# A fourth row slot for the symmetry test during the second product

### What is the reference?

```python
def adjacent_mat(adj):
    adj = adj + jnp.eye(adj.shape[0], dtype=adj.dtype)
    deg = jnp.sum(adj, axis=1)
    dinv = jnp.where(deg > 0, deg ** (-0.5), 0.0).astype(adj.dtype)
    return dinv[:, None] * adj * dinv[None, :]
...
adj = adjacent_mat((A_c + A_c.T) * 0.5)
y = Coefficient2 @ adj          # Coefficient2 and A are both adj
y = y @ x
...
x = _layernorm(x + _L0_gnn_ref(x, adj, adj), axis=-1)
x = _layernorm(x + _L1_gnn_ref(x, adj, ...), axis=-1)
x = _layernorm(x + _L2_gnn_ref(x, adj, ...), axis=-1)
x = _layernorm(x + _L3_gnn_ref(x, adj, ...), axis=-1)
```

### What does the change do?

A fourth slot is laid over tiles 10 to 13 of `pair_a`, whose old content is dead once the first product has ended. Load 24 (the turned rows of unit 4) is the first to use it and waits for the end of the first product; from then on the loads go round four slots, each waiting for the load four before it in that order. The comparisons read their rows from the slots so numbered. Nothing that is computed changes.

```diff
@@ -40,6 +40,7 @@
 
 
 SLOTS = 3
+SPARE_FROM, SPARE_TILES = 8, (10, 14)
 MISS = 1e-11
 LONE = 0.005
 FAR = 4096.0
@@ -203,6 +204,7 @@
     x = carve(0, [T, D], FP32)
     x3 = carve(0, [T, 2, D], FP16)
     stage = [carve(32768 + 8192 * s, [N], FP32) for s in range(SLOTS)]
+    stage.append(pair_a[:, SPARE_TILES[0]:SPARE_TILES[1]].rearrange("p k h d -> p (k h d)").bitcast(FP32))
     wraw = pair_b[:, T - K4:T].rearrange("p k h d -> p (k h d)").bitcast(FP32).rearrange("p (k d) -> p k d", d=D)
     hbuf = [carve(57344 + 2048 * b, [D], FP32) for b in range(2)]
     qbuf, sbuf = carve(61440, [D], FP32), carve(63488, [D], FP32)
@@ -280,11 +282,25 @@
     total, part_total, inv, early_scale, last_scale = (a_diag[:, OWN * i:OWN * (i + 1)] for i in range(5))
     good_rows, top_good = wstats[:, T + 1:T + 2], wstats[:, T + 2:T + 4]
 
+    CHECK = T
+    SPARE = CHECK + SPARE_FROM
+
+    def slot(n):
+
+        if n < SPARE:
+            return n % SLOTS
+        if n == SPARE:
+            return SLOTS
+        return slot(n - SLOTS - 1)
+
+    def slot_before(n):
+
+        return n - SLOTS if n < SPARE else n - SLOTS - 1
+
     def landed(n):
 
-        return 16 * sum(1 if i < T else len(CHECK_UNITS[(i - T) // 2]) for i in range(n % SLOTS, n + 1, SLOTS))
-
-    CHECK = T
+        return 16 * sum(1 if i < T else len(CHECK_UNITS[(i - T) // 2]) for i in range(n + 1) if slot(i) == slot(n))
+
     LOADS = CHECK + 2 * len(CHECK_UNITS)
     FIRST_UNITS = len(CHECKS_FIRST)
     unit_of = {i: u for u, unit in enumerate(CHECK_UNITS) for i in unit}
@@ -293,7 +309,7 @@
 
         u = unit_of[i]
         at = i * P if i == CHECK_UNITS[u][0] else 0
-        return stage[(CHECK + 2 * u + plain) % SLOTS][:, at:at + N - i * P]
+        return stage[slot(CHECK + 2 * u + plain)][:, at:at + N - i * P]
 
     def turned_slot(i):
         return slot_part(i, 0)
@@ -356,10 +372,12 @@
         def _(sp):
             jump_ahead(sp)
             for n in range(LOADS):
-                if n >= SLOTS:
-                    for name, value in slot_free(n - SLOTS):
+                if n == SPARE:
+                    sp.wait_ge(S("p1_done"), T)
+                elif n >= SLOTS:
+                    for name, value in slot_free(slot_before(n)):
                         sp.wait_ge(S(name), value)
-                arrived = S(f"rows_in{n % SLOTS}")
+                arrived = S(f"rows_in{slot(n)}")
                 if n < T:
                     sp.dma_start(stage[n % SLOTS], a["adj"][n * P:(n + 1) * P, :]).then_inc(arrived, 16)
                     sp.dma_start(x[:, n, :], a["x"][n * P:(n + 1) * P, :]).then_inc(S(f"x_in{n % 8}"), 16)
@@ -809,7 +827,7 @@
             def symmetric(i):
 
                 for n in (CHECK + 2 * unit_of[i], CHECK + 2 * unit_of[i] + 1):
-                    dve.wait_ge(S(f"rows_in{n % SLOTS}"), landed(n))
+                    dve.wait_ge(S(f"rows_in{slot(n)}"), landed(n))
                 dve.scalar_tensor_tensor(turned_slot(i), turned_slot(i), 1.0, plain_slot(i), ALU.mult, ALU.not_equal,
                                          accum_out=asym[:, i:i + 1]).then_inc(S("asym"), 1)
```

### What does the profiler show before the change?

The page is one execution under the profiler, slowest core; times in us unless marked ns, Lnnn a source line. Parts: engine busy times, 40 slices in busy tenths (PEclk is TensorE's granted clock), DMA queues, the critical chain, the costliest instruction groups (busy, mean ns, idle before and its releaser), DMA issues.

```text
span 383.1 us, 5402 instructions; the slowest of 8 cores (379.5 to 383.1 us)
## 1 busy us (share of the span) xinstructions
PE 356.7 (93%) x2022; PEld 174.9 (46%) x2022; DVE 273.2 (71%) x542; ACT 168.4 (44%) x226; POOL 68.3 (18%) x139
## 2 busy tenths in 40 slices
PE   0899999999999999899999999999987999999894
PEld 0434344444444444344444454554535675555441
DVE  1876664589977559698987877884467673777874
ACT  2466656542145505575544564222443424254440
POOL 4322222400000022021211130002142222001001
PEclk9999999999999999999999999999998999999998
DMA  7999999970144634956554205042745513000001
GB/s 200 282 321 336 335 341 336 333 257 0 33 134 135 212 85 124 258 145 173 137 168 151 70 27 166 28 137 78 179 163 183 199 54 137 29 1 2 0 3 56
DMA packets 16205, 57.54 MB, mean 150 GB/s; under 512 B 2201, under 2 KB 2993, under 8 KB 12978
## 3 DMA queue, kind: packets, MB, share of 16 engines
q1 hardware_dynamic: 12242, 45.11, 38.0%
q0 software_dynamic: 1344, 7.87, 6.0%
q10 hardware_dynamic: 2592, 4.21, 2.9%
HBM read 52.45 MB, written 4.73 MB: 149 GB/s over the span
## 4 chain that ended last, share of the span: by engine, by line
PE 61%; DVE 11%; DMA 10%; ACT 8%; POOL 5%; issue 4%; SPq 0%; ACTq 0%; POOLq 0%; DVEq 0%
PE psum L1309 33%; PE psum L1409 11%; DMA arena<-in_adj 8%; ACT big L519 5%; PE psum L1342 3%; DMA scal<-in_scalars 2%; PE psum L1459 2%; PE psum L1290 2%; PE psum L1594 1%; PE psum L1522 1%; PE psum L1469 1%; POOL small L443 1%; PE psum L1493 1%; PE psum L1426 1%; DVE big L721 1%
## 5 line engine op out<-in xcount | busy, mean ns | idle before, releaser
L1309 PE MATMUL psum<-big 128*128 128x512 f16 x744 | 165.4, 379 | 0.0
L1309 PEld LDWEIGHTS psum<-big 128*128 128x128 f16 x744 | 71.9, 98 | 83.1
L1409 PE MATMUL psum<-big 128*128 128x512 f16 x256 | 58.7, 379 | 0.4 <-DVE arena L1044 0.4
L1290 PE MATMUL psum<-big 128*128 128x512 f16 x210 | 47.9, 380 | 2.0 <-DVE big L735 1.9
L1409 PEld LDWEIGHTS psum<-big 128*128 128x128 f16 x256 | 24.2, 98 | 26.7 <-DVE arena L1044 0.9
L1290 PEld LDWEIGHTS psum<-big 128*128 128x128 f16 x210 | 19.4, 98 | 30.0 <-DVE big L735 8.5
L567 ACT ACTIVATE arena<-psum,small 128x512 f32<-128x512 f32 x16 | 11.0, 689 | 46.2 <-PE psum L1342 46.2
L456 POOL TENSOR_SCALAR small<-small 128x1 f32<-128x1 f32 x16 | 8.8, 553 | 121.6 <-DVE small L864 121.6
L519 ACT ACTIVATE big<-arena 128x2048 f32<-128x2048 f32 x15 | 28.5, 1898 | 0.1
L735 DVE SCALAR_TENSOR_TENSOR big<-arena,small,big 128x512 f16<-128x512 f32 x16 | 12.0, 750 | 21.7 <-ACT big L525 21.7
L531 ACT ACTIVATE big<-arena,small 128x512 f16<-128x512 f32 x16 | 11.4, 721 | 34.4 <-DVE arena L755 26.4
(11 more groups left out here) (236 smaller groups left out, 460.7 us busy)
## 6 DMA issues: line engine op xcount, KB each, us to landing
arena<-in_adj SPq DMA_DIRECT2D x17, 1024.0 KB, 8.9
arena<-in_x SPq DMA_DIRECT2D x16, 256.0 KB, 9.5
x_scratch<-arena ACTq DMA_DIRECT2D x16, 256.0 KB, 4.4
arena<-row_scratch SPq DMA_DIRECT2D x1, 1024.0 KB, 12.1
arena<-in_adjT SPq DMA_DIRECT2D x1, 1024.0 KB, 11.7
big<-in_L_w SPq DMA_DIRECT2D x1, 1024.0 KB, 13.5
arena<-in_W_k SPq DMA_DIRECT2D x1, 1024.0 KB, 6.9
arena<-in_W_qT SPq DMA_DIRECT2D x1, 1024.0 KB, 6.6
```

The lines of the kernel that those rows point to most:

```text
L1290: last = pe.matmul(psum[:, j, :], B[:, k, j * P:(j + 1) * P], v1[:, k, h, :], start=(k == 0 and h == 0), stop=(k == T - 1 and h == 1), ski ...
L1309: last = pe.matmul(psum[:, bank(s), :], B[:, k, i * P:(i + 1) * P], v[:, k, h, :], start=(k == first and h == 0), stop=(k == T - 1 and h = ...
L1409: last = pe.matmul(psum[:, bank(THIRD + t), :], b_turned(t, k), v3[:, k, h, :], start=(k == 0 and h == 0), stop=(k == T - 1 and h == 1), s ...
```

### How long did it take before?

| what | value |
|---|---|
| time, median of 3 | 388.04 us (388.0 to 389.56) |
| profiled execution: time, span of its slowest core (7) | 386.28 us, 383.1 us |
| spans of cores 0 to 7 | 380.2, 381.5, 382.4, 379.5, 380.0, 381.8, 381.2, 383.1 us |
| TensorE, VectorE, ScalarE busy, core 7 | 356.7, 273.2, 168.4 us |
| second product, core 7 | about 130 to 261 us |
| its steady step on TensorE (the supports, line 1342, start at 185.63, 193.62, 201.62) | 8.0 us |
| DMA in 150 to 160 us | 232 GB/s, 0.90 of the engines' time |

### Did it help?

New time over old: 0.9952, so close to no change.

The kernel with the fourth slot takes 386.74 us (median), the kernel before 388.49 us in the same comparison: ratio 0.9952, 95% interval 0.9938 to 0.9966. The ratio leaves out the executions in which a die ran at a lower clock, so it differs a little from the quotient of the medians. The forecast was 386.4 us.

The account below looks back on a forecast made before the run. TensorE was taken to bound the second product. Closing core 7's gaps saves 2.0 us, core 5 caps the gain at 1.9, and 1.6 us was taken for possible loss: 386.4 us, range 385.1 to 388.1.

Parts of the forecast that it names:

- the two gaps of the slowest core: TensorE on core 7 in the second product: idle 2.0 us, the longer gap 1.6 us; both go, 383.1 to 381.1.
- capped it at 1.9 us: Core 5, span 381.8 us, waits only 0.6 us and would end at 381.2: slowest core gains 1.9 us at most.
- what might stay: Some gain may be lost where the plain load still comes late, so 1.6 us is taken.
- the unit's plain rows load alone: Check 5's plain load, second product: starts near 148.5, takes about 4 us, lands near 152.8 before VectorE asks at 153.8.
- its step from sum to sum: VectorE in the second product: 10.9 us falls to 7.7, less than TensorE's 8.0 per tile; the 0.4 us gap goes too.
- The way to the other side: Earlier loads run beside other cores' transfers, plain load still takes 8 us, gaps stay, later loads delayed a microsecond: 389.0 us.

### Why was the prediction right?

**The main cause.** The change takes 0.48% (ratio 0.9952, interval 0.9938 to 0.9966) because the transposed (turned) rows of the test's sixth unit, whose blocks are 1408 columns wide, are loaded some 7.6 us earlier. Before, both loads of this unit were issued within 0.4 us, their rows were there 8.0 us later on the slowest core, and VectorE sat idle for up to 4.28 us (3.18 on the slowest core). VectorE's work for the support stood behind that wait in its order, ScalarE's copy of the turned quantised rows stood behind that work, and so TensorE stood idle for up to 2.7 us (1.6 on the slowest core). After, these gaps are gone on all cores, and the second product takes 120.8 to 121.0 us on every core where it took 120.8 to 123.7.

**Shown by two runs from both sides.** With the four slots in place but each load held until the moment at which three slots would have allowed it, the gain was gone (ratio 1.0002, interval 0.9976 to 1.0028). So it is the time of issue, not the place of the rows. With three slots and only VectorE's order changed, the comparison put behind the support and the quantisation, the gain was the same as the change's (ratio 0.9954, interval 0.9937 to 0.997). So late rows cost only what stands behind them.

**The size.** The prediction took the two gaps of the slowest core, 2.0 us, as the most that could come, capped it at 1.9 us by the core with the third longest span (381.8 us), which had only 0.6 us of gap, and allowed 0.3 us for what might stay. Measured: 0.48% of 388.5 us, which is 1.9 us, and no gap was left. The second product of cores without a gap before did not get shorter by more than 0.1 us. That the gain lies so close to the cap is partly luck: the cap was worked out from one execution, and which core is slowest differs from execution to execution.

**A term that was off.** The prediction had the unit's plain rows load alone, in about 4 us, so that VectorE would not wait at all and its step from sum to sum would take 7.7 us, less than TensorE's 8.0. On core 7 the step took 8.57 us. In fact the turned rows of the next unit go out 0.37 us behind them, since their slot is free as well, and the rows were there only 6.1 us after their issue (150.47 to 156.60); VectorE still waits 0.82 us on core 7. No run has the plain load go out alone, so what it would take then is not shown. It did no harm, because the step has slack: in every core's pair of waits with the loads held back, TensorE's gap was VectorE's wait less 1.55 or 1.56 us. The prediction had no such term; here it had luck, since the gain came out right only because what was left of the waits, 1.61 us at most, stayed at that bound.

**The way to the other side.** The prediction feared that the earlier loads would run beside other cores' transfers and the gaps would stay. With the fourth slot joining one unit later something like it happened, though with one more load of the core's own: three loads were issued within 0.85 us, VectorE waited 4.99 us on one core, and the kernel took 390.57 us (ratio 1.0064, interval 1.0039 to 1.0088). The slot has to join early enough to send the unit's turned rows ahead; joining later, it adds a third load to the burst. What that loss is made of stays open: the one profiled execution, 387.81 us, was the fastest of six and doesn't show it.

**From the gap back to the load.** The Trainium skill, in Perfetto Trace Analysis, section Optimization Strategy, says to look for gaps on the engine that limits, to find what the work behind a gap waits for, and to make that start sooner or end faster. The trace agrees: the chain from TensorE's 1.6 us back over ScalarE and VectorE to one pair of loads gave the cause, and starting one of them sooner closed the gap.

**What a single profile would have misled on.** Core 7's span fell by 2.1 us, from 383.1 to 381.0, where the prediction had 381.1; that agreement is luck. Its sums begin 2.0 us later than before, the second product is 2.4 us shorter, and 48 matmuls of the third product take 1.7 us less (5.40 in place of 7.07) because the clock did not fall there, as told in the last section. Only lengths of the stage that was changed, on all cores, and the repeated times bear the conclusion.

### What carries over to other kernels?

Measure how much of an off-path engine's wait reaches the limiting engine before sizing a fix: here the first 1.56 us were free and the rest cost one for one, and once, with the loads held back, 1.7 us more where the clock fell behind the gap. One more buffer helped where it sent one of two awaited transfers 7.6 us ahead of the other; where it only added a third transfer to the burst it did harm. And putting late-arriving side work behind the main work in an engine's order bought the same 0.5% with no buffer at all.

### What did the runs show of the hardware?

After an idle time of 1.97 us in the third product, the next 48 matmuls took 7.07 us on some cores and 5.40 on others, in the same execution and with the same wait before them. Before, these were cores 0, 4, 6 and 7; after, cores 1, 3 and 4. Core 0 after is an exception: its clock fell some 4 us earlier, behind a wait of 2.09 us (0.58 from 286.3 to 289.2 us), and it waited only 0.70 us ahead of the 48 matmuls. The rows of core 7, before and then after:

```profile
291.64 7.07 PE L1459 MATMUL psum<-big,arena 128*128 128x256 f16 x48 [1.97 <-issue]
```

```profile
291.20 5.40 PE L1477 MATMUL psum<-big,arena 128*128 128x256 f16 x48 [1.98 <-issue]
```

The windows of core 7 (columns: length, PE, PEld, DVE, ACT, POOL busy, granted clock, DMA share, GB/s), before and then after:

```profile
291.60:296.50 4.90, 4.86 (x30) 3.67 (x31) 2.61 (x4) 0.00 (x0) 2.65 (x4) 0.65 0.52 171
```

```profile
291.20:296.40 5.20, 5.20 (x48) 4.67 (x49) 2.69 (x5) 0.00 (x0) 2.84 (x4) 1.00 0.48 159
```

A mean granted clock of 0.65 is a stretch spent partly at 1.2 GHz; after, it was at 2.4 GHz throughout. The same happened once in the second product: with the loads held back, 16 matmuls behind an idle time of 2.15 us took 5.30 us in place of 3.62 on one core, at a granted clock of 0.57, while an idle time of 2.67 us on another core of that execution was followed by 3.62 us as usual. The 1.67 us between the two rows of core 7 is nearly as much as the whole gain, on cores that differ from execution to execution, so that the span of one core in one execution can't tell a change of this size.
